# Attention scores from separate q and k of 32 columns, stacked by SBUF DMAs, in an eight-core audio tower

### What is the reference?

```python
q = jnp.einsum('btd,hrd->bhtr', x, Q)          # 8 heads, r = 32, d = 64
k = jnp.einsum('bud,hrd->bhur', x, K)
scores = jnp.einsum('bhtr,bhur->bhtu', q, k) / sqrt(d)
attn = jax.nn.softmax(scores, axis=-1)
ctx = jnp.einsum('bhtu,bud->bhtd', attn, x)
out = jnp.einsum('bhtd,hde->bte', ctx, VO)
```

### What does the change do?

The folded matrix is gone. q and k are made one by one and kept as f16 high and low parts; one tile of 128 rows holds q of four heads (32 columns each), another k of the same four heads. HEADS is 4 (q and k of two groups), and `z@b.k` now makes these four tiles. The scores of a pair are two products over 64 rows instead of three: the 64 rows of a head hold high and low part of its 32 columns in turn. `q_both` (high, low) meets `k_twice` (high, high), and `q_shift` (constant or shift row, high) meets `k_one` (one or zero, low). A new step `stack` on SyncE fills the four tiles for each pair by four DMAs from SBUF to SBUF (16 stacks in all), and `clear` on GpSimd sets the rows that aren't moved. The first two pairs of the first sequence take their maxima straight from `z_all`, over 32 rows. VectorE writes the maxima as f16 into `shift`, without `neg_max` and without the scaling step. The tables are new throughout; the first warm-up has 52 products (38 before), those ahead of the first scores 301 (192), those behind the last scores 44 (89).

```diff
@@ constants
+GROUPS = PAIRS // 2
+HEADS = 2 * GROUPS
-ONE = 512.0
+ZQ = 1.0 / 32768.0
+HEAD_LOGIT = (LIN * ZQ) ** 2
@@ tables: PE up to the first scores and around the later stacks, SP's beginning
-warm@0.38 xq@0 warm@0.16 spread_bn@0 conv@0 warm@0.3 fold_heads@0.0 fold_heads@0.1 warm@0.24 turn_head_peaks@0
-warm@0.6 spread_heads@0 warm@0.16 xt1@0 warm@0.16 z@0.0 warm@0.9 max@0.0 z@0.1 z@0.2 turn_wo@0 max@0.1 z@0.3 warm@0.9
-max@0.2 warm@0.19 max@0.3 warm@0.22 shift@0.0 max@0.4 xq@1 warm@0.14 max@0.5 fold_model@0 scores@0.0 max@0.6 conv@1
+warm@0.52 xq@0 warm@0.12 conv@0 spread_bn@0 warm@0.15 turn_heads@0.0 warm@0.2 turn_heads@0.1 warm@0.15 xq@1 warm@0.35
+turn_head_peaks@0 warm@0.9 spread_heads@0 conv@1 warm@0.12 xt1@0 warm@0.20 z@0.0 z@0.1 warm@0.22 max@0.0 z@0.2
+warm@0.14 max@0.1 turn_wo@0 z@0.3 warm@0.16 max@0.2 warm@0.24 max@0.3 fold_model@0 warm@0.14 max@0.4 shift@0.0
+warm@0.15 xq@2 max@0.5 warm@0.24 max@0.6 scores@0.0 max@0.7 scores@0.1 ctx@0.0 scores@0.2 turn_weight_peaks@0 ctx@0.1
...
+ctx@1.8 ctx@1.9 xt1@2 xq@3 scores@1.10 max@1.15 z@2.0 z@2.1 gate@0 y@0.0 y@0.1 y@0.2 shift@1.3 ctx@1.10 scores@1.11
+max@2.0 y@0.3 max@2.1 scores@1.12 ctx@1.11 max@2.2 scores@1.13 z@2.2 z@2.3 max@2.3 scores@1.14 ctx@1.12 shift@2.0
...
-heads_split@0.0 heads_split@0.1 max@0.0 max@0.1 wo_turned@0 max@0.2 max@0.3 shift@0.0 max@0.4 max@0.5 max@0.6 max@0.7
+heads_split@0.0 conv@1 heads_split@0.1 max@0.0 moments1@1 max@0.1 wo_turned@0 max@0.2 max@0.3 max@0.4 centre1@1
...
-root1@0 z_low@0.0 signs@1 z_low@0.1 signs@2 consts@0 z_low@0.2 z_low@0.3 vo_first@0 root1@1 split_weights@0 z_low@1.0
+signs@1 root1@0 z_low@0.0 z_low@0.1 clear@0 signs@2 root1@1 z_low@0.2 z_low@0.3 consts@0 z_low@1.0 split_rows@0
...
-shift@0.0 shift@0.1 shift@0.2 shift@0.3 sums@0.0 sums@0.1 sums@0.2 shift@1.0 sums@0.3 shift@1.1 shift@1.2 rows@0
+stack@0.0 shift@0.0 stack@0.1 stack@0.2 shift@0.1 stack@0.3 shift@0.2 stack@1.0 rows@0 shift@0.3 stack@1.1 sums@0.0
+sums@0.1 sums@0.2 shift@1.0 stack@1.2 sums@0.3 shift@1.1 stack@1.3 sums@1.0 shift@1.2 stack@2.0 shift@1.3 sums@1.1
@@ tiles
-        z_all = sb("z_all", [P, PAIRS, 2, 512], F16)
+        z_all = sb("z_all", [P, HEADS, 2, 512], F16)
+        q_both, q_shift, k_twice, k_one = (sb(n, [P, PAIRS, 512], F16) for n in ("q_both", "q_shift", "k_twice", "k_one"))
-        neg_max = sb("neg_max", [P, SLOTS])
@@ SyncE
             def move_shift(b, p):
                 sp.wait_ge(shift_in.sem, shift_in.at(b, p))
-                sp.dma_start(z_all[0:D + 1:D, p, 0, :], shift_rows[:]).then_inc(shift_moved.sem, 16)
+                if b == 0:
+                    sp.wait_ge(stacks_cleared, 1)
+                sp.dma_start(q_shift[0:D + 1:D, p, :], shift_rows[:]).then_inc(shift_moved.sem, 16)
+            def stack(b, p):
+                g, mine = p // 2, slice(p % 2 * D, (p % 2 + 1) * D)
+                q, k = 2 * g, 2 * g + 1
+                sp.wait_ge(heads_lo_in.sem, heads_lo_in.at(b, k))
+                if b == 0:
+                    sp.wait_ge(stacks_cleared, 1)
+                else:
+                    sp.wait_ge(scores_ready.sem, scores_ready.at(b - 1, last_scores(p)))
+                sp.dma_start(q_both[:, p, :], z_all[mine, q, :, :]).then_inc(first_stacked[p].sem, 16)
+                sp.dma_start(k_twice[:, p, :], z_all[mine, k, 0:1, :].broadcast_to([D, 2, 512])).then_inc(first_stacked[p].sem, 16)
+                sp.dma_start(q_shift[1:P:2, p, :], z_all[mine, q, 0, :]).then_inc(second_stacked[p].sem, 16)
+                sp.dma_start(k_one[1:P:2, p, :], z_all[mine, k, 1, :]).then_inc(second_stacked[p].sem, 16)
@@ GpSimd
+            def clear_stacks(b, k):
+                link(g.memset(k_one[:].bitcast(F32), 0.0))
+                for s in range(2):
+                    link(g.memset(k_one[s * D:s * D + 1], 1.0))
+                g.memset(q_shift[:].bitcast(F32), 0.0).then_inc(stacks_cleared, 1)
@@ ScalarE and GpSimd, before z_all is written again
-                    act.wait_ge(scores_ready.sem, scores_ready.at(b - 1, last_scores(k)))
+                    for p in range(k // 2 * 2, k // 2 * 2 + 2):
+                        act.wait_ge(first_stacked[p].sem, first_stacked[p].at(b - 1))
+                        act.wait_ge(second_stacked[p].sem, second_stacked[p].at(b - 1))
@@ VectorE
             def maxima(b, m):
-                v.tensor_reduce(neg_max[:].rearrange("p (q s t) -> p q s t", q=PAIRS, s=2)[:, p, :, t], m_pair[:, :, 0:T],
+                past = shift_turned.back(b, p, 2)
+                if t == 0 and past:
+                    dve.wait_ge(shift_turned.sem, shift_turned.at(*past))
+                v.tensor_reduce(shift[p % 2][:, 0:2 * NB].rearrange("p (s t) -> p s t", s=2)[:, :, t], m_pair[:, :, 0:T],
                                 axis=AX, op=ALU.max, negate=True).then_inc(max_ready.sem, 1)
-            def scale_shift(b, p):
...
@@ TensorE
-            def fold_heads(b, k):
...
+            def turn_heads(b, k):
...
+                for h in range(k * 2 * GROUPS, (k + 1) * 2 * GROUPS):
+                    for c in range(2):
+                        at = (2 * k + c) * P + h % (2 * GROUPS) * R0
+                        last = t_.transpose(s_bank[0][:, at:at + R0], heads_in[:, h, c].rearrange("r s d -> r (s d)"), id32[0:R0, 0:R0])
             def scores_for_maxima(b, m):
                 p, t = divmod(m, NB)
+                natural = b == 0 and p < 2
                 if t == 0:
-                    pe.wait_ge(heads_hi_in.sem, heads_hi_in.at(b, p))
+                    if natural:
+                        pe.wait_ge(heads_hi_in.sem, heads_hi_in.at(0, 1))
+                    else:
+                        pe.wait_ge(first_stacked[p].sem, first_stacked[p].at(b))
...
-                    last = product(m_pair[:, s, 0:T], [(z_all[half(s), p, 0, columns(t)], xt1[b % 2][half(s), 0, 0:T])])
+                    q, k_ = q_both[half(s), p], k_twice[half(s), p]
+                    if natural:
+                        rows_ = slice(p * D + s * R0, p * D + (s + 1) * R0)
+                        q, k_ = z_all[rows_, 0, 0], z_all[rows_, 1, 0]
+                    last = product(m_pair[:, s, 0:T], [(q[:, columns(t)], k_[:, 0:T])])
             def scores(b, m):
...
+                    pe.wait_ge(first_stacked[p].sem, first_stacked[p].at(b))
+                    pe.wait_ge(second_stacked[p].sem, second_stacked[p].at(b))
...
-                for n, (x_part, z_part) in enumerate(((0, 0), (1, 0), (0, 1))):
+                for n, (k_, q) in enumerate(((k_twice, q_both), (k_one, q_shift))):
                     for s in range(2):
-                        last = t_.matmul(s_bank[s], xt1[b % 2][half(s), x_part, columns(j)], z_all[half(s), p, z_part, :],
-                                         start=n == 0, stop=n == 2, skip_group_check=True)
+                        last = t_.matmul(s_bank[s], k_[half(s), p, columns(j)], q[half(s), p, :],
+                                         start=n == 0, stop=n == 1, skip_group_check=True)
```

More of the change, by code:

```diff
@@ L95 @@
[L95 to L99, removed]
@@ L110 @@
-scores@3.4 max@3.10 ctx@3.2 ctx@3.3 scores@3.5 max@3.11 xt3@1 vo@2.2 scores@3.6 max@3.12 zl@1 shift@3.2 vo@2.3
-max@3.13 scores@3.7 ctx@3.4 ctx@3.5 max@3.14 scores@3.8 lg@1.0 lg@1.1 rl@0 vl@1 lg@1.2 scores@3.9 ctx@3.6 ctx@3.7
-scores@3.10 max@3.15 ctx@3.8 xt2@2 lg@1.3 scores@3.11 shift@3.3 hid@2 av@1 scores@3.12 ctx@3.9 ctx@3.10 ctx@3.11
-scores@3.13 gate@2 y@2.0 scores@3.14 ctx@3.12 ctx@3.13 scores@3.15 y@2.1 ctx@3.14 ctx@3.15 y@2.2 vo@3.0 sums@3.0
-vo@3.1 y@2.3 vo@3.2 vo@3.3 e1@0.0 e1@0.1 e1@0.2 xt4@1 warm@0.9 rh@1 e2@0.0 e2@0.2 e1@1.0 e1@1.1 rl@1 xt2@3 warm@0.9
@@ new lines @@
+max@0.14 scores@0.9 ctx@0.7 max@0.15 scores@0.10 ctx@0.8 max@1.0 shift@0.3 scores@0.11 max@1.1 ctx@0.9 scores@0.12
+max@1.2 ctx@0.10 scores@0.13 max@1.3 ctx@0.11 scores@0.14 max@1.4 shift@1.0 ctx@0.12 ctx@0.13 max@1.5 scores@0.15
+ctx@0.14 max@1.6 scores@1.0 ctx@0.15 max@1.7 scores@1.1 ctx@1.0 max@1.8 scores@1.2 shift@1.1 vo@0.0 sums@0.0 max@1.9
+scores@1.3 vo@0.1 vo@0.2 vo@0.3 max@1.10 scores@1.4 ctx@1.1 ctx@1.2 max@1.11 scores@1.5 ctx@1.3 max@1.12 scores@1.6
+shift@1.2 conv@2 ctx@1.4 scores@1.7 ctx@1.5 ctx@1.6 scores@1.8 max@1.13 xt2@0 ctx@1.7 scores@1.9 hid@0 max@1.14
@@ new lines @@
+ctx@2.7 scores@2.9 max@2.13 xt1@3 lg@0.0 lg@0.1 scores@2.10 max@2.14 z@3.0 z@3.1 ctx@2.8 scores@2.11 xt2@1 lg@0.2
+lg@0.3 max@2.15 hid@1 av@0 z@3.2 shift@2.3 ctx@2.9 ctx@2.10 max@3.0 gate@1 y@1.0 z@3.3 max@3.1 scores@2.12 ctx@2.11
+max@3.2 scores@2.13 y@1.1 scores@2.14 max@3.3 y@1.2 shift@3.0 max@3.4 scores@2.15 ctx@2.12 max@3.5 ctx@2.13 ctx@2.14
+ctx@2.15 max@3.6 scores@3.0 y@1.3 xt4@0 vo@2.0 sums@2.0 max@3.7 scores@3.1 ctx@3.0 max@3.8 scores@3.2 vo@2.1 shift@3.1
+vo@2.2 scores@3.3 max@3.9 rh@0 vo@2.3 max@3.10 scores@3.4 ctx@3.1 max@3.11 scores@3.5 ctx@3.2 ctx@3.3 scores@3.6
@@ new lines @@
+max@3.12 xt3@1 shift@3.2 ctx@3.4 max@3.13 scores@3.7 rl@0 zl@1 vl@1 max@3.14 scores@3.8 ctx@3.5 ctx@3.6 scores@3.9
```

(10 more changed lines are left out.)

192 lines of the change are left out of this document (86 added, 106 removed).

### What did one profiled run look like?

How to read it: one execution, slowest core, us unless ns; L and a number is a source line. 1 busy time by engine, 2 the same in 40 slices (tenths; PEclk the granted TensorE clock), 3 DMA queues, 4 the chain that set the end, 5 groups by cost and what they waited for, 6 DMA issues and landing times.

```text
span 285.7 us, 5605 instructions; the slowest of 8 cores (281.9 to 285.7 us)
## 1 busy us (share of the span) xinstructions
PE 270.4 (95%) x2010; PEld 134.8 (47%) x2010; DVE 218.3 (76%) x567; ACT 152.4 (53%) x215; POOL 139.3 (49%) x269
## 2 busy tenths in 40 slices
PE   7898999999999999999999999999999989889992
PEld 7775423223623333453354325545336465566652
DVE  2567799875989967887969775893878888896675
ACT  2023565777558836575794547648631871324630
POOL 6305851398763165583202576540067617675264
PEclk9779999999999999999999999999999999999998
DMA  6800000000000000000000000000000000000000
GB/s 169 267 2 2 1 3 1 0 5 1 0 2 1 3 0 0 5 0 2 0 3 0 2 3 2 1 3 1 3 1 1 2 0 2 16 7 18 2 15 23
DMA packets 4595, 4.10 MB, mean 14 GB/s; under 512 B 3320, under 2 KB 3768, under 8 KB 4440
## 3 DMA queue, kind: packets, MB, share of 16 engines
q1 hardware_dynamic: 4440, 3.55, 4.6%
q10 hardware_dynamic: 128, 0.20, 0.3%
HBM read 3.12 MB, written 0.52 MB: 13 GB/s over the span
## 4 chain that ended last, share of the span: by engine, by line
PE 64%; DVE 19%; POOL 8%; issue 4%; ACT 3%; DMA 1%; POOLq 0%; DVEq 0%; ACTq 0%
PE g_bank L1316 23%; PE c_bank L1485 17%; PE s_bank L1469 13%; DVE neg_max L1110 5%; PE m_bank L1316 5%; PE s_bank L1338 2%; POOL vo_tmp L730 1%; DMA bn_col<-bn_pack 1%; DVE o_tmp L1277 1%; ACT e_t L916 1%; DVE hid_lo L1158 1%; POOL vo_tmp L731 1%; PE s_bank L1316 1%; DVE y_tmp L1191 1%; POOL h L736 1%
## 5 line engine op out<-in xcount | busy, mean ns | idle before, releaser
L1110 DVE TENSOR_REDUCE neg_max<-m_bank 128x2 f32<-128x1020 f32 x64 | 78.1, 1220 | 24.6 <-PE m_bank L1316 24.1
L841 ACT ACTIVATE probs<-s_bank,exp_scale 128x1024 f32<-128x1024 f32 x64 | 71.3, 1114 | 46.1 <-PE s_bank L1469 46.0
L1485 PE MATMUL c_bank<-probs,xn 128*64 128x512 f32 (+1 forms) x256 | 64.7, 610 | 0.0
L1469 PE MATMUL s_bank<-z_all,xt 64*128 64x512 f16 x384 | 52.7, 379 | 0.2
L708 POOL TENSOR_TENSOR ln_r<-ln_var,minus_half 128x4 f32<-128x4 f32 x16 | 17.0, 1062 | 55.2 <-DVE ln_var L1054 55.1
L1469 PEld LDWEIGHTS s_bank<-z_all,xt 64*128 64x128 f16 x384 | 15.0, 94 | 29.2 <-ACT probs L841 13.0
L1485 PEld LDWEIGHTS c_bank<-probs,xn 128*64 128x64 f32 (+1 forms) x256 | 14.5, 135 | 27.5 <-issue 25.0
L724 POOL TENSOR_TENSOR z_all<-z_whole,z_all 128x512 f16<-128x512 f32 x16 | 18.7, 1174 | 17.5 <-ACT z_whole L816 17.5
L1316 PE MATMUL m_bank<-xt,z_all 64*128 64x510 f16 x128 | 24.6, 381 | 1.7 <-DVE neg_max L1110 1.4
L1338 PE MATMUL s_bank<-idb 128*128 128x128 bf16 x281 | 23.6, 248 | 1.6 <-POOL idb L623 1.6
L1338 PEld LDWEIGHTS s_bank<-idb 128*128 128x128 bf16 x281 | 20.8, 114 | 3.8 <-POOL idb L623 1.6
(11 more groups left out here) (241 smaller groups left out, 496.6 us busy)
## 6 DMA issues: line engine op xcount, KB each, us to landing
wide<-wide_pack SPq DMA_DIRECT2D x1, 1164.0 KB
x_in<-x SPq DMA_DIRECT2D x4, 256.0 KB, 6.8
w_raw<-lin_pack SPq DMA_DIRECT2D x1, 400.0 KB
out<-out_sb SPq DMA_DIRECT2D x4, 96.0 KB
z_all<-shift_rows SPq DMA_DIRECT2D x16, 2.0 KB
sum_rows<-context SPq DMA_DIRECT2D x16, 4.0 KB
attn_in<-attn_pack ACTq DMA_DIRECT2D x1, 192.0 KB, 4.5
out<-out_sb SPq DMA_DIRECT2D x4, 31.5 KB
```

The costliest lines, as they stand in the source:

```text
L841: a.activation(probs[m % PROBS][:], s_pair[:], ACT.Exp, scale=exp_scale[:, p:p + 1]).then_inc(probs_ready.sem, 1)
L1110: v.tensor_reduce(neg_max[:].rearrange("p (q s t) -> p q s t", q=PAIRS, s=2)[:, p, :, t], m_pair[:, :, 0:T], axis=AX, op=ALU.max, negate=T ...
L1469: last = t_.matmul(s_bank[s], xt1[b % 2][half(s), x_part, columns(j)], z_all[half(s), p, z_part, :], start=n == 0, stop=n == 2, skip_group ...
L1485: last = t_.matmul(c_bank[s * D:(s + 1) * D, :], xn1[b % 2][0:keys, j, :], probs[q % PROBS][0:keys, s, :], start=j == 0, stop=j == NB - 1, ...
```

### What were the times without the change?

| | us |
|---|---|
| median of 3 runs | 287.79 (285.88 to 289.66) |
| the profiled run, its device time | 287.45 |
| its span, core 0 (the slowest) | 285.7 |
| spans of cores 1 to 7 | 282.6, 285.5, 282.2, 282.8, 284.1, 281.9, 285.2 |
| mean granted clock of cores 0 to 7 | 0.985, 0.998, 0.985, 0.995, 1.000, 0.993, 0.999, 0.984 |
| busy on core 0: PE, DVE, ACT, POOL | 270.4, 218.3, 152.4, 139.3 |

### Did it help?

Run time went down by 2.7%.

The changed kernel takes 279.36 us in the median of 4 runs (279.04 to 281.03), the kernel before 287.41 in 4 runs beside it (285.88 to 289.66): a ratio of 0.9725, 95% interval 0.9683 to 0.9768. It is faster, by 2.7%, where 3.4% was forecast; 1.4 us above the forecast of 278, within the range of 272 to 285. In some executions of any of these kernels the cores of one die run slower at a lower granted clock; all medians, ranges and ratios leave those out. The profiled execution took 279.35 us, 1.85 more than the span of its slowest core, 277.5.

A forecast was written before the change was run, and what follows sets the result against it. TensorE, or the exponential's loop where nothing is laid between, bounds the middle; 285.7 + 4.0 - 13.8 + 0.2 + 1.0 - 1.1 = 276.0 us span, 278 us as program time; range 272 to 285.

The forecast's parts named there:

- The product: Middle: six score products a block become four, 64 blocks x 0.215 us, so TensorE saves 13.8 us.
- the moved content: Work the new tables move across the middle's borders: +0.2 us in the middle, -1.1 in the tail.
- Rival A: Middle: gain lost to the fixed order, as waits for VectorE's reductions or the exponential; half lost, 285 us; chance 0.14.
- I count them at nothing: Middle: VectorE's 16 scaling steps go, counted as no gain; some 2.4 us should VectorE become the bound.
- The front: Before the first scores: separate q and k, moments and a seventh pair of maxima; first scores 34.3 against 30.3, +4.0 us.
- Hidden, but with no slack: First scores: the first stack's last part lands at 34.3, just when TensorE is ready; a 3.4 us transfer costs 0.8.
- The landing of 2.6: Stacks: a DMA of 128 or 64 KB takes 2.6 us from issue to landing.
- Stacks of the later sequences: Sequences 2 and 3, before first maxima: 6.6 us needed against 6.5; with the first stack +1.0 us, bounds 0 to 1.8.
- Rival C: SyncE: stacks late in each of 12 later pairs, 1.3 us each to reach 293.5 us; chance 0.06.
- a full clock on all cores from 7 us on: Sign to look for: no core's granted clock falls after 7 us.
- Rival B: Front: the clock still falls because of waits at the maxima; costs 3.1 us, so 281 us; chance 0.10.
- Tail: After the middle: loses 1.9 us of work and gets 0.9, counted as -1.1 us.

The follow-up runs named there:

- the candidate: Changed kernel with the clearing ahead of the low parts, first scores ahead of max@0.6, more warm products at two tail waits: 279.47 us, ratio 0.9719.

### Why was the prediction right, and where it missed?

**The product: right in size, by way of a second gain.** -13.8 less the moved content stood in the sum. Taking the product out of the old kernel saves 11.7 of busy time in the middle, but only 5.9 of its length and 7.0 of the program's time. The putting back shows 12.4 in the middle and 14.0 in the median under the new order. The steady block was right (1.81 to 1.86).

**The total: partly luck.** The span fell by 8.2 where 9.7 was forecast, because a middle that came out 2.7 worse was set off in part by a front 0.9 and a tail 0.3 better. The front's 0.9 is itself what two larger misses leave of each other (below).

**Rival A, half right.** Its 7 lost out of 13.8 is what the old order does. Under the new order most of it came back. The prediction took the tables as given and costed only what they move across borders; it had no term for what they save.

**"I count them at nothing" (the scaling steps): failed.** Covering idle time of VectorE was named as the cover. They are worth 1.2 us of the middle, in the new order. The likely reason is that a step of 0.25 stands between two reductions that TensorE's next maxima wait for; no run tests it. The bound of 2.4 had the right order. The middle's -11.3 at full clock is then -12.4 for the product, as the putting back shows (1.1 short of 13.5), and +1.1 for all the rest. In this rest are the scaling steps, -1.2, the stacks, +0.2, and the moved content, +0.2 by the forecast. That leaves +1.9, which no run took apart.

**The front: +4.0 forecast, +3.1 measured, by two errors of opposite sign.** "From the convolution at about 9.5" failed: it starts at 7.02, since it no longer stands behind spread_bn. From there the peaks' transposition takes 6.7, where 5.9 was counted, and comes at 13.71 instead of 15.4. From it to the first maxima 6.5 (5.9 before): +0.6 for two more evictions, where 1.1 was counted. So 20.18, not 22.3. From there the seventh maxima take 11.6, as forecast (1.2 + 10.3). The stack's chain, forecast at 4.2 from the end of the clearing to the last landing, took 5.6 up to the first scores (27.71 to 33.36): 0.61 an issue instead of 0.52, one issue of 1.59, and the shift's behind them all. The clearing itself started 2.0 earlier than forecast, at 22.03, and ran 5.7, not 6.1. "Hidden, but with no slack" became a wait of 1.17. The +3.1 itself holds for core 0 only, whose clock fell for 6.8 us near 10 us in the kernel before. On the cores without such a fall in either kernel (1, 3, 4 and 6) the first scores came at 26.6 to 27.3 and now come at 32.7 to 34.1, 5.4 to 6.9 later. That is what the longer front costs at one clock; on core 0 the clock that no longer falls pays for a part of it, as the prediction had it.

**The landing of 2.6: right within 0.6.** 2.4 for 128 KB, 2.0 and 2.1 for 64 in the median. The Trainium skill (DMA: Bandwidth & Descriptors, Anatomy of one DMA) fits its fixed part and its rate to DMAs that GpSimd issues; taken over to SyncE's, they make an estimate of 2.3 and 2.15, within 0.15 of the rows.

**Stacks of the later sequences: the term of +1.0 was mis-sized,** 0.2 measured. The needed 6.6 against 6.5 was a sum of worst neighbours. The margin is thin all the same, but at other places: with 1.2 us more per stack the first maxima of sequence 2 come only 0.3 late, while TensorE waits in sequence 0 and, for 1.2 to 1.5 us, for a shift at the last pair of sequence 2. Rival C was priced by the stacks' own wait; what is hit hardest is the shift behind them.

**The clock: "a full clock on all cores from 7 us on" was right on six cores of eight.** The fall at 10 us is gone from the changed kernel (before, the first scores came at 26.6 to 30.3 over the cores, after at 32.7 to 34.1), and the warm-up's first line alone was worth 2.0 us in the old kernel. I had no separate term for it: it was hidden in comparing core 0 alone. Rival B came true at another place, 35 us, at 1.4 instead of 3.1. Five kernels keep that wait, at 0.2 to 1.4 us. Near 35 us two cores of eight fell in three of them (the changed one, the one without later stacks, the one with scaling steps), three in the one with the old first line, and none in the one with the product put back. With the wait longer all eight fell; filled, or gone by the early clearing, none; gone in the candidate, one. So the falls go with a long wait. That the short one brings them isn't shown, since each kernel has one trace and none of eight cores fell also with the wait in place. Which core falls isn't told by its own wait either: in the changed kernel core 6 fell after 0.41, and cores 4, 5 and 7 did not after 1.05 to 1.10.

**Tail:** -1.4, forecast -1.1, or -1.3 with the 64th block.

### What carries over to other kernels?

Take a product out of a TensorE-bound loop and look at the idle rows at once: with fixed orders it comes back as waits for the next slowest engine, and here a kernel with a new order gained another 5.5 us of the middle beside the edit's 5.9. A transfer that seems free must be made longer as well as taken away: removal said 0.2 us, lengthening by 1.2 said 7.6, of which 3.5 are waits in the middle. And before a rearrangement with a longer front is kept, the small edit alone (here the product and the warm-up's first line) is to be timed: it was as fast, at the price of x's low part.
